# Two graph layers on one core: opening, change of layers and end rebuilt

### Which function is being tuned?

```python
h = jnp.maximum(_layernorm(x, axis=-1), 0.0)
# layer one
bw = jnp.sign(weight)                      # 256x256
ba = jnp.maximum(jnp.sign(h), 0.0)         # 1 where x is above its row's mean
x = x + jax.nn.relu(adj @ (ba @ bw.T))
h = jnp.maximum(_layernorm(x, axis=-1), 0.0)
# layer two
head = (adj > 0).astype(adj.dtype)
head = head / jnp.maximum(jnp.sqrt(jnp.sum(head * head, axis=-1, keepdims=True)), 1e-12)
inc = adj + head
x = x + (inc @ h) / jnp.sum(inc, axis=-1, keepdims=True)
```

### What does the change do?

- Opening. GpSimd adds the two halves of an `x_t` chunk (`halves`), so that one matmul with the averaging matrix makes the mean where there were two. The first four batches (`EARLY`) have their `hi` and `lo` made between the last chunks; `x` is loaded after that; TensorE waits for 15 stored features instead of 16 before its first batch.
- Change of layers. PSUM banks are dealt anew: the accumulators of layer two lie in banks 2 to 5, the norms in 0 and 1, `u_ps` in bank 1 for two batches and then in 6 and 7, so that TensorE no longer waits for `sums` of the last group. The last group's sums are taken one batch later.
- Reloads of `h`'s low part: two are issued in the last group of layer one (at batches 20 and 28), the other six in the first group of layer two, each about six batches ahead of its use, on two semaphores in turn.
- The last chain keeps its small operands and `h` in PSUM; in all groups the Newton step multiplies the radicand first.
- End. The last batch finishes one half of the features first; that half is copied and transposed apart, into four banks, and the last rows are stored in two DMAs.

Core of the diff (renamed operands of the small operations and declarations left out):

```diff
+        def u_ps(k, j):
+            return ps[:, 1, :] if k < INCS else ps[:, 6 + j, :]
...
         def norm_ps(q):
-            return ps[:, 2 + q, :]
+            return ps[:, q, :]
...
         def acc2_t(q, f):
-            return ps[:, 4 + 2 * q + f, :]
+            return ps[:, 2 + 2 * q + f, :]
...
         def acc2(q, t):
-            return ps[:, 4 + 2 * q + t // 2, (t % 2) * D:(t % 2 + 1) * D]
+            return ps[:, 2 + 2 * q + t // 2, (t % 2) * D:(t % 2 + 1) * D]
+
+        def final(t):
+            return ps[:, (2, 3, 6, 7)[t], 0:D]
...
+        h_last = ps[:, 4:6, :].rearrange("p b (t d) -> p (b t) d", d=D)
+        last = {"sums": in_psum(256, (TILES, 3)), "mv": in_psum(272, (TILES, 2)), "rt": in_psum(288, (2, TILES)),
+                "sq": in_psum(304, (2, TILES)), "r0": r0[:], "ra": in_psum(336, (2, TILES)),
+                "rb": in_psum(352, (2, TILES)), "rc": in_psum(368, (2, TILES)), "deg": deg[:],
+                "deg2": ps[:, 1, 400:400 + TILES]}
...
             for q in range(XTS):
                 load_xt(q, q)
-            for b in range(PARTS):
+            for c in range(XTS, G):
+                sp.wait_ge(binary_ready, c - XTS + 1)
+                load_xt(c, c % XTS)
+                if c >= G - 2 * EARLY and c % 2:
+                    load_adj(0, (c - G + 2 * EARLY) // 2)
+            for b in range(EARLY, SLOTS):
                 load_adj(0, b)
-            for i in range(1, G // XTS):
-                for q in range(XTS):
-                    sp.wait_ge(binary_ready, XTS * (i - 1) + q + 1)
-                    load_xt(XTS * i + q, q)
-            for b in range(PARTS, SLOTS):
-                load_adj(0, b)
...
+            for c in range(G):
+                pool.wait_ge(xt_in[c % XTS], 16 * (c // XTS + 1))
+                if c > 1:
+                    pool.wait_ge(mean_ready, c - 1)
+                nc.gpsimd.tensor_tensor(halves[:, c % 2, :], xt_buf[c % XTS][:, 0:GW], xt_buf[c % XTS][:, GW:2 * GW],
+                                        ALU.add).then_inc(halves_added, 1)
...
+            def split_hi(g, b):
                 act.wait_ge(adj_in[b % SLOTS], landed(g, b))
                 act.wait_ge(parts_free, g * NB + b + 1)
                 nc.scalar.activation(hi[:, b % PARTS, :], adj[:, b % SLOTS, :], ACT.Copy).then_inc(hi_ready, 1)
...
+            for c in range(G):
+                act.wait_ge(xw_ready, c + 1)
+                nc.scalar.activation(feats[:, c * TILES:(c + 1) * TILES, D:2 * D],
+                                     xw_banks(c % 2).rearrange("p b (t d) -> p (b t) d", d=D),
+                                     ACT.Copy).then_inc(xw_stored, 1)
+                if c >= G - EARLY - 1 and c < G - 1:
+                    split_hi(0, c - G + EARLY + 1)
+
+            def split1(g, b):
+                if g or b >= EARLY:
+                    split_hi(g, b)
                 if masked_by_act(b):
...
                 act.wait_ge(rad_ready, c + 1)
-                nc.scalar.activation(sq[:], rt[:], ACT.Sqrt).then_inc(root_ready, 1)
+                nc.scalar.activation(small(c)["sq"], small(c)["rt"], ACT.Sqrt).then_inc(root_ready, 1)
...
             def load_h_lo(m):
                 tiles = slice(8 * m, min(8 * m + 8, J - TILES))
                 act.wait_ge(hlo_stored, 16 * min(2 * m + 2, G - 1))
-                if m:
-                    act.wait_ge(hlo_in, 16 * m)
-                act.dma_start(feats[:, tiles, D:2 * D].bitcast(F32), hlo_v[:, tiles, :]).then_inc(hlo_in, 16)
+                act.wait_ge(parts_free, PARTS + K1 - NB + 4 * m + 4)
+                if m > 1:
+                    act.wait_ge(hlo_in[m % 2], 16 * (m // 2))
+                act.dma_start(feats[:, tiles, D:2 * D].bitcast(F32), hlo_v[:, tiles, :]).then_inc(hlo_in[m % 2], 16)
...
-                    if last and b % 4 == 3 and b > 4:
-                        load_h_lo(b // 4 - 1)
+                    if g == 0 and b == EARLY:
+                        load_x(0, 0)
+                        load_x(1, 1)
+                    if last and b in (20, 28):
+                        load_h_lo((b - 20) // 8)
...
             def copy_norms(g, q):
+                if g == 1:
+                    act.wait_ge(stats, G * 10)
...
-            load_x(0, 0)
-            act.wait_ge(x_in, 16)
-            load_x(1, 1)
...
+            def evacuate_last():
+                act.wait_ge(half_done, 1)
+                act.wait_ge(turned_back, G - 1)
+                nc.scalar.activation(turned[:, 0, :], acc2_t(1, 0), ACT.Copy).then_inc(turned_in, 1)
+                act.wait_ge(parts_free, PARTS + 2 * K1)
+                nc.scalar.activation(turned[:, 1, :], acc2_t(1, 1), ACT.Copy).then_inc(turned_in, 1)
...
-                        if b == 3:
-                            load_h_lo(NB // 4 - 1)
-                        if b == 7:
+                        if b % 4 == 2 and b // 4 + 2 < NB // 4:
+                            load_h_lo(b // 4 + 2)
+                        if b == 8:
...
-                    if b == 13:
+                    if b == (26 if first else 13):
...
+            evacuate_last()
+            for t in range(0, TILES, 2):
+                act.wait_ge(acc_free, 2 + 2 * G + t // 2)
+                act.dma_start(out_v[:, (G - 1) * TILES + t:(G - 1) * TILES + t + 2, :], xg[:, 1, t:t + 2, :]
+                              ).then_inc(out_stored, 16)
+            act.wait_ge(out_stored, 16 * (G + 1))
...
+            def split_lo(g, b):
+                k = g * NB + b
+                dve.wait_ge(hi_ready, k + 1)
+                nc.vector.tensor_tensor(lo[:, b % PARTS, :], adj[:, b % SLOTS, :],
+                                        hi[:, b % PARTS, :].bitcast(F32), ALU.subtract).then_inc(lo_ready, 1)
+
+            for c in range(G):
+                make_binary(c, c // XTS + 1, c % XTS)
+                if c >= G - EARLY:
+                    split_lo(0, c - G + EARLY)
...
+                if c == G - 1:
+                    dve.wait_ge(inc_ready, JB * INCS)
+                nc.vector.tensor_copy(small(c)["sums"], acc[:, :, D:D + 3]).then_inc(acc_free, 1)
...
-                for j in range(JB):
-                    if not (first and b == 0):
-                        dve.wait_ge(inc_ready, JB * (k - 1) + j + 1)
+                def take_u(j):
+                    if k or j:
+                        dve.wait_ge(inc_ready, JB * (k - 1) + j + 1 if k >= INCS else JB * k + j)
                     nc.vector.scalar_tensor_tensor(
-                        out=u_ps[:, j, :], in0=adj[:, b % SLOTS, tiles[j]], scalar=0.0, in1=norm_ps(q),
+                        out=u_ps(k, j), in0=adj[:, b % SLOTS, tiles[j]], scalar=0.0, in1=norm_ps(q),
                         op0=ALU.is_gt, op1=ALU.mult).then_inc(u_ready, 1)
-                if first and b < INCS:
+
+                def add_u(j):
+                    dve.wait_ge(u_ready, JB * k + j + 1)
+                    nc.vector.tensor_tensor(inc[:, b % INCS, tiles[j]], adj[:, b % SLOTS, tiles[j]],
+                                            u_ps(k, j), ALU.add).then_inc(inc_ready, 1)
+
+                if k < INCS:
+                    take_u(0)
                     if b:
                         dve.wait_ge(nnz_ready, G)
                     else:
                         dve.wait_ge(counted, K1)
+                    add_u(0)
+                    take_u(1)
+                    add_u(1)
                 else:
+                    if k == INCS:
+                        dve.wait_ge(x1_ready, G)
+                        dve.wait_ge(acc_free, 2 + G)
+                    take_u(0)
+                    take_u(1)
                     dve.wait_ge(lo_ready, K1 + k + 1 - INCS)
-                for j in range(JB):
-                    dve.wait_ge(u_ready, JB * k + j + 1)
-                    nc.vector.tensor_tensor(inc[:, b % INCS, tiles[j]], adj[:, b % SLOTS, tiles[j]],
-                                            u_ps[:, j, :], ALU.add).then_inc(inc_ready, 1)
...
                     ins = nc.vector.scalar_tensor_tensor(
-                        out=xg[:, q, t, :], in0=acc2(q, t), scalar=rdeg[:, bass.ds(g * TILES + t, 1)],
+                        out=xg[:, q, t, :], in0=final(t) if g == G - 1 else acc2(q, t),
+                        scalar=rdeg[:, bass.ds(g * TILES + t, 1)],
                         in1=xg[:, q, t, :], op0=ALU.mult, op1=ALU.add)
+                    if g == G - 1 and t == 1:
...
-                        if b == 0:
+                        if b == 1:
                             sum_up(c, 1)
-                        if b in (3, 4):
-                            take_stats(c, 1, range(2 * b - 6, 2 * b - 4))
-                        if b == 6:
+                        if b in (4, 5):
+                            take_stats(c, 1, range(2 * b - 8, 2 * b - 6))
+                        if b == 7:
                             take_radicands(c)
-                        if b == 9:
+                        if b == 10:
                             invert_roots(c)
```

(124 more changed lines are left out.)

39 lines of the change are left out of this document (22 added, 17 removed).

### What did one profiled run look like?

How to read it: one execution, slowest core, us unless ns; L and a number is a source line. 1 busy time by engine, 2 the same in 40 slices (tenths; PEclk the granted TensorE clock), 3 DMA queues, 4 the chain that set the end, 5 groups by cost and what they waited for, 6 DMA issues and landing times.

```text
span 2515.0 us, 40086 instructions
## 1 busy us (share of the span) xinstructions
PE 2483.3 (99%) x14736; PEld 2186.1 (87%) x14736; DVE 2258.6 (90%) x3648; ACT 1502.7 (60%) x1571; POOL 1234.4 (49%) x524
## 2 busy tenths in 40 slices
PE   8999999999999999899999999999999999999999
PEld 4999999999999999878888888888888888888887
DVE  4899999999999999799899898888898989988996
ACT  4899999999999999634334334334333333333333
POOL 0000000000000000179888888888888888888886
PEclk9999999999999999999999999999999999999999
DMA  7888888888888889956666566566656656656662
GB/s 238 283 289 306 299 299 299 298 297 297 299 297 300 296 301 315 341 182 222 199 197 206 192 208 203 193 212 199 208 198 200 208 187 207 209 193 211 195 201 85
DMA packets 204229, 601.66 MB, mean 239 GB/s; under 512 B 18368, under 2 KB 66816, under 8 KB 204032
## 3 DMA queue, kind: packets, MB, share of 16 engines
q1 hardware_dynamic: 152080, 545.59, 65.1%
q10 hardware_dynamic: 51952, 53.52, 6.6%
HBM read 574.36 MB, written 24.67 MB: 238 GB/s over the span
## 4 chain that ended last, share of the span: by engine, by line
PE 95%; DMA 2%; DVE 1%; issue 1%; ACT 1%; POOL 0%; ACTq 0%; DVEq 0%; SPq 0%
PE ps L748 37%; PE ps L694 19%; PE ps L700 19%; PE ps L754 18%; DMA feats<-hlo_scratch 1%; PE ps L653 1%; PE ps L763 1%; PE ps L663 1%; DVE inc_ring L605 0%; DVE ps L593 0%; ACT hi_ring L271 0%; ACT inc_ring L275 0%; DMA inc_ring<-x_t 0%; DMA x_group<-x 0%; POOL lo_ring L253 0%
## 5 line engine op out<-in xcount | busy, mean ns | idle before, releaser
L253 POOL TENSOR_TENSOR lo_ring<-inc_ring,hi_ring 128x1024 fp32r<-128x1024 f32 x512 | 1233.2, 2410 | 1265.1 <-ACT hi_ring L373 1261.7
L373 ACT ACTIVATE hi_ring<-inc_ring 128x1024 fp32r<-128x1024 f32 x512 | 543.6, 1062 | 877.9 <-PE ps L754 691.9
L748 PE MATMUL ps<-hi_ring,feats 128*128 128x512 f32 x4096 | 1037.6, 395 | 6.5 <-ACT hi_ring L373 5.0
L748 PEld LDWEIGHTS ps<-hi_ring,feats 128*128 128x128 f32 x4096 | 769.3, 188 | 189.4 <-issue 4.1
L605 DVE TENSOR_TENSOR inc_ring<-adj_ring,ps 128x512 f32<-128x512 f32 x1024 | 657.6, 684 | 111.5 <-POOL lo_ring L253 110.5
L456 DVE TENSOR_TENSOR lo_ring<-adj_ring,hi_ring 128x1024 fp32r<-128x1024 f32 x512 | 623.6, 1221 | 70.2 <-ACT hi_ring L271 68.3
L593 DVE SCALAR_TENSOR_TENSOR ps<-adj_ring,ps 128x512 f32<-128x512 f32 x1024 | 659.1, 690 | 0.0
L694 PE MATMUL ps<-feats,hi_ring 128*128 128x258 f32 x4096 | 580.4, 285 | 11.7 <-ACT hi_ring L271 11.7
L271 ACT ACTIVATE hi_ring<-adj_ring 128x1024 fp32r<-128x1024 f32 x512 | 537.6, 1054 | 84.6 <-PE ps L700 60.2
L700 PE MATMUL ps<-feats,lo_ring 128*128 128x258 f32 x4096 | 577.5, 284 | 0.0
L754 PE MATMUL ps<-lo_ring,feats 128*128 128x512 f32 x2048 | 558.6, 395 | 1.2 <-POOL lo_ring L253 1.2
(11 more groups left out here) (52 smaller groups left out, 294.6 us busy)
## 6 DMA issues: line engine op xcount, KB each, us to landing
adj_ring<-adj_packed SPq DMA_DIRECT2D x1024, 512.0 KB, 4.3
x_group<-x ACTq DMA_DIRECT2D x16, 512.0 KB, 7.4
x_scratch<-x_group ACTq DMA_DIRECT2D x16, 512.0 KB, 6.3
x_group<-x_scratch ACTq DMA_DIRECT2D x16, 512.0 KB, 5.0
out<-x_group ACTq DMA_DIRECT2D x16, 512.0 KB, 5.3
hlo_scratch<-h_lo ACTq DMA_DIRECT2D x15, 512.0 KB, 4.9
feats<-hlo_scratch ACTq DMA_DIRECT2D x7, 1024.0 KB, 10.0
inc_ring<-x_t SPq DMA_DIRECT2D x8, 512.0 KB, 3.9
```

The source lines that it names most:

```text
L253: nc.gpsimd.tensor_tensor(lo[:, s, :], inc[:, s % INCS, :], hi[:, s, :].bitcast(F32), ALU.subtract).then_inc(lo_ready, 1)
L373: nc.scalar.activation(hi[:, b % PARTS, :], inc[:, b % INCS, :], ACT.Copy).then_inc(hi_ready, 1)
L748: mm(acc2_t(q, f), feats[:, JB * b + j, at:at + P], hi[:, b % PARTS, j * GW:(j + 1) * GW], start=b == 0 and j == 0 and part == 0, stop=Fal ...
```

### How long did it take before?

| what | value |
|---|---|
| median time | 2517.74 us |
| profiled execution, time | 2516.7 us |
| its span | 2515.0 us |
| TensorE (PE) busy | 2483.3 us, 99% |
| VectorE (DVE) busy | 2258.6 us, 90% |
| ScalarE (ACT) busy | 1502.7 us, 60% |
| GpSimd (POOL) busy | 1234.4 us, 49% |
| DMA, mean over the span | 239 GB/s |
| granted TensorE clock, mean | 0.995 |
| chain that ended last, by engine | PE 95%, DMA 2%, DVE 1%, issue 1%, ACT 1% |

### What was expected?

TensorE, 99% busy, was taken to bound the kernel, so only its idle time, low-clock stretches and work outside the adjacency products could be won. 2517.7 - 13 (opening) - 16 (change of layers) - 1.5 (end) = 2487 us, range 2477 to 2499.

### Did it help?

Faster: a run takes 1.1% less time than it did.

The changed kernel takes 2488.89 us, median of four runs (2485.46 to 2491.24), against 2517.77 us before (median of four): a ratio of 0.9886, 95% interval 0.9868 to 0.9903. The span of the profiled execution fell from 2515.0 to 2486.9 us, by 28.1 us.

A forecast was written before the change was run, and what follows sets the result against it.

The forecast's parts named there:

- the opening: Up to the first batches: shorter chunks, first batch following the last product at once at usual pace; about 13 us won.
- the change of layers: Layer one into layer two: waits for `hi`, sums, tiny operations and low clock, 20 us, of which 16 won.
- The reloads of `h`'s low part: Layer one: 5.9 us of TensorE's waits from ScalarE blocked on reloads, and about 4.5 from low clock.
- The last chain in PSUM: First group of layer two: 5.0 us from tiny operations up to 2.28 us each, expected below 0.3 in PSUM.
- residue: Change of layers: 4 of the 20 us left as not won, because VectorE has little slack there.
- One item inside it: Change of layers: 1.4 us counted for TensorE's wait for the sums.
- The step: Opening: last eight chunks at about 2.5 us each, last product ending near 45 us, first batch following at once.
- The end: After the last product: half of the 1.02 us copy, half of the transposes, part of the store; 1.5 us won.
- The rival for a slower kernel: Layer two: six reloads hold up ScalarE or adjacency stream about 8 us each, 2535 us; slower by over 0.2%: chance 0.03.

### Why was the prediction right, and where it was wrong?

The forecast was 2487 us and the kernel took 2488.89: the direction and the main mechanisms were right. Of its three terms the opening was put 5 us too high and the change of layers 2 us too low; that the total came within 2 us is in part luck.

**The main cause is the change of layers, 17.9 of the 28.1 us by which the profiled execution became shorter** (10.07 between the third adjacency batch and the first product of layer two, and 7.87 from there to the end of layer two); the forecast had 16. It has two parts, shown apart by putting each back alone:

- The reloads of `h`'s low part. With them back in layer one, each waiting for the one before, the stretch from the third batch to layer two took 995.37 us instead of 984.98, and the kernel 2498.1 us. The forecast read the cost as ScalarE blocked in its order behind a landing: 5.9 us of TensorE's waits and some 4.5 of low clock, 10.4 us. In the trace of before TensorE waited 1.92 and 3.90 us behind such landings. Put back, they cost 10.4 us by that mechanism, but as 7.9 us of waits and 2.5 of slower running, because the largest gap, 5.33 us, now stood before layer two; that the sum is the same is partly chance. With the reloads at the same places, each waiting only for the one two before it, the kernel took 2493.28 us: TensorE waited 0.4 us inside layer one at 390 GB/s of DMA traffic, and of the loss of 5.4 us, 4.7 came behind the last batch from ScalarE's next DMA issue, which took 6.62 us. In the changed kernel, with six of the eight in the first group of layer two and each about six batches ahead of its use, no wait of TensorE is put down to them.
- The last chain in PSUM. With its small operands back in SBUF layer two took 1451.43 us instead of 1442.13 and the kernel 2495.76 us. Six tiny operations on VectorE with all operands in SBUF then ended only with GpSimd's running instruction and took 0.95 to 2.28 us each; the same six took 0.15 to 0.17 us with an operand in PSUM. The other tiny operations of the chain stayed below 0.4 us either way. The Trainium skill says why (SBUF — State Buffer, "Who interferes with whom"): VectorE and GpSimd share a port pair under an exclusive lock, and VectorE needs it when it has two SBUF inputs while GpSimd reads SBUF, or works in a 2-port mode, which a tensor_scalar can enter. The traces agree: the six are tensor_scalar operations or have two SBUF inputs, and two of them ended at 1059.52 and 1070.38 us, GpSimd's instructions at 1059.49 and 1070.36.

The forecast left 4 us of waits in this part as residue; 2.7 were left (1.80 before the first product of layer two, then 0.29, 0.32 and 0.29). That the two parts undone alone sum to 19.7 us, 1.8 above what was won, means that each kernel with one part undone took a little longer there than the kernel before (by 0.3 and 1.4 us).

**One item inside it was wrong:** the forecast counted 1.4 us for the wait on the sums that the new banks make needless. That wait is gone, and from the count matmul to the first product of layer two it is now 2.05 us (1037.29 to 1039.34) where it was 1.71 (1055.93 to 1057.64). Before, `hi` of that batch was ready only at 1056.34 + 1.06 = 1057.40 us, so the wait for the sums cost 0.24 us beyond it; the wait for `hi` took its place. The lines of before:

```profile
1056.34 1.06 ACT L373 ACTIVATE hi_ring<-inc_ring 128x1024 fp32r<-128x1024 f32 x1 [4.33 <-DVE inc_ring L605]
...
1057.64 2.12 PE L748 MATMUL ps<-hi_ring,feats 128*128 128x512 f32 x8 [1.45 <-DVE sums L496]
```

**The opening was the term that failed: 8.2 us for a forecast of 13**, counted up to the third adjacency batch, where the steady pace begins (in the profiles of four kernels with this opening, 8.2 to 10.7). The step was that the last eight chunks would take 2.5 us each with the four early parts between them (the `hi` and `lo` of the first four adjacency batches, made ahead), the last product end near 45 us and the first batch start at once at full pace. The chunks took 2.81 us (and 2.22 in the first half, for 2.0 forecast), and the last product was over at 49.99 us. The first batch did follow at once, but TensorE had waited up to 1.95 us before, and the granted clock was 0.83 over the first 5.4 us (0.55, near its lower level, over the first 2): the first two batches took 4.72 us where 3.82 is their usual time (1.91 each). With the `hi` and `lo` of the first four batches made after the last chunk the chunks took 2.36 us, the last product was over at 44.89 us, and the kernel took 2486.6 us, not to be told from 2488.89 by its interval. So the early parts won nothing that can be measured: what they save behind the last chunk they cost ahead of it, because ScalarE's rounding and VectorE's subtraction stand in the chain to the next comparison. What did win in the opening are two other parts. One is one mean matmul instead of two: with two again, and those parts made late, the third batch began at 57.51 us instead of 52.31 and the kernel took 2492.05 us instead of 2486.6. The other is whatever made that kernel still 5.1 us sooner at the third batch than the kernel before (62.59), although its chunks took 2.59 us, as before. It had no run of its own, but 3.69 of the 5.1 us lie between last product and first batch, 5.84 us before and 2.15 there, and the trace of before shows ScalarE standing 3.58 us in that gap behind a load of `x`, which the change issues later:

```profile
55.14 2.01 ACT L271 ACTIVATE hi_ring<-adj_ring 128x1024 fp32r<-128x1024 f32 x2 [3.58 <-DMA x_group<-x]
```

**The end** won 1.9 us for 1.5 forecast: the copy after the last product takes 0.60 us instead of 1.02, the transposes behind it 0.66 instead of 1.09, and from VectorE's last operation to the end of the span it is 2.6 us (2484.29 to 2486.9) instead of 3.4 (2511.55 to 2515.0), with two smaller stores in place of one; what each of these is worth was not tried apart.

**The rival for a slower kernel**, reloads in layer two holding up ScalarE or the adjacency stream by some 8 us each, did not come about: TensorE's only waits in layer two are the 0.9 us shortly after its first product.

### What carries over to other kernels?

Where an engine issues DMAs between its compute instructions, a wait for a landing stops its compute too, and so did here, once, an issue into a queue with two large loads outstanding: issue such transfers several steps ahead of use, spread out, and in a stretch with DMA share to spare. Before counting a wait as a gain, look for what would have come next: the sums' 1.45 us were worth 0.24. And work pulled ahead into a pipeline that another engine paces has to fit into the slack of every engine it touches, or it pays for itself.

### What had not been expected of the hardware

- An issue of a DMA by ScalarE, 0.42 us in the changed kernel, took 6.62 us when two reloads of the same queue were outstanding; this was seen once, and SyncE's issues in that time took 0.33 us each.
- A VectorE operation on four or eight values per partition took 2.28 us with its operands in SBUF while GpSimd computed, and 0.17 in PSUM; the 128x1024 subtraction that makes `h`'s low part took 2.24 us with `h` in SBUF before and 1.22 with `h` in PSUM after.
- Two stretches of 985 and 1442 us repeated to 0.01 and 0.02 us between kernels that left them alone; what varied was the opening, by 2.5 us between the profiles of four kernels with the same opening.
